# Software-pipelining the attention stage of a fused layer across chunks: next chunk's layer norm and projections inside this chunk's quantization

**Profiler page.** One profiled execution on the slowest core, in us unless ns is written; L12 is line 12 of the kernel. 1 busy time (PEld: TensorE's weight loads), 2 busy tenths in 40 slices (PEclk: granted clock), 3 DMA queues, 4 the chain that ended last, 5 costly groups with the idle time before them and its releaser, 6 DMA issues.

```text
span 10922.4 us, 60020 instructions; the slowest of 8 cores (10857.7 to 10922.4 us)
## 1 busy us (share of the span) xinstructions
PE 3718.3 (34%) x17280; PEld 1574.5 (14%) x17280; DVE 6266.1 (57%) x7717; ACT 1235.2 (11%) x1878; POOL 239.1 (2%) x445
## 2 busy tenths in 40 slices
PE   0000333333333333333234443344433434334433
PEld 0000111111111111111111111111111211111111
DVE  8999444444444444444365556755567555675556
ACT  0000111111111121111100000000000000000000
POOL 0000000000000000000000000000000000000000
PEclk9999856665555666666567666676776777767777
DMA  3111111111111111111311110011100111101110
GB/s 72 43 51 49 34 35 38 35 36 37 35 35 38 40 37 36 40 35 35 74 29 38 38 38 21 28 38 38 38 24 28 35 38 38 29 24 36 35 38 29
DMA packets 547445, 408.76 MB, mean 37 GB/s; under 512 B 479280, under 2 KB 479280, under 8 KB 546096
## 3 DMA queue, kind: packets, MB, share of 16 engines
q10 hardware_dynamic: 469184, 113.87, 5.1%
q0 software_dynamic: 51872, 189.30, 4.7%
q1 hardware_dynamic: 26064, 101.76, 3.0%
HBM read 118.53 MB, written 180.88 MB: 27 GB/s over the span
## 4 chain that ended last, share of the span: by engine, by line
DVE 49%; DMA 16%; PE 14%; issue 7%; DVEq 6%; ACT 4%; ACTq 4%; SPq 0%; POOLq 0%; PEldq 0%; POOL 0%
DVE bfar L278 10%; DVE bfar L271 10%; DMA bfar<-hqs 8%; PE ps L455 7%; DVE ps L262 3%; DVE ps L265 3%; DVE bfar L267 3%; DVE far L254 3%; DVEq L282 3%; DVE bfar L287 2%; DMA hqs<-bfar 2%; ACT bfar L538 2%; DVE bfar L783 2%; PE ps L746 2%; PE ps L769 2%
## 5 line engine op out<-in xcount | busy, mean ns | idle before, releaser
L455 PE MATMUL ps<-bfar 128*128 128x512 bf16 x3072 | 726.0, 403 | 2622.8 <-DMA bfar<-xn1s 2622.8
L278 DVE SCALAR_TENSOR_TENSOR bfar<-ps,bfar 128x1024 bf16<-128x1024 f32 (+2 forms) x1232 | 1500.5, 1218 | 95.8 <-issue 4.3
L769 PE MATMUL ps<-bfar 128*128 128x512 bf16 (+1 forms) x3072 | 770.9, 421 | 1365.8 <-ACT bfar L758 1365.8
L271 DVE SCALAR_TENSOR_TENSOR bfar<-ps,bfar 128x1024 bf16<-128x1024 f32 (+2 forms) x924 | 1125.5, 1218 | 71.3 <-issue 2.6
L831 PE MATMUL ps<-bfar 128*128 128x512 bf16 x2816 | 724.0, 405 | 1277.9 <-DMA bfar<-hqs 1277.9
L746 PE MATMUL ps<-bfar 128*128 128x512 bf16 (+1 forms) x3072 | 762.7, 418 | 668.8 <-DVE far L851 265.4
L851 DVE TENSOR_TENSOR far<-far,ps 128x1024 f32<-128x1024 f32 x64 | 78.2, 1221 | 1317.5 <-PE ps L831 1120.0
L455 PEld LDWEIGHTS ps<-bfar 128*128 128x128 bf16 x3072 | 313.5, 102 | 3034.7 <-issue 2760.4
L633 PE MATMUL ps<-bfar 128*128 128x512 bf16 x1024 | 352.8, 521 | 928.5 <-DVE far L652 660.7
L470 DVE CAST bfar<-ps 128x512 bf16<-128x512 f32 x384 | 265.9, 693 | 700.8 <-PE ps L455 700.8
L783 DVE TENSOR_TENSOR bfar<-ps,bfar 128x2816 bf16<-128x2816 f32 x64 | 197.9, 3092 | 746.3 <-PE ps L769 546.9
(11 more groups left out here) (67 smaller groups left out, 3219.6 us busy)
## 6 DMA issues: line engine op xcount, KB each, us to landing
hqs<-bfar POOLq DMA_DIRECT2D x64, 704.0 KB, 3.4
far<-x SPq DMA_DIRECT2D x64, 512.0 KB, 6.4
x1s<-far POOLq DMA_DIRECT2D x64, 512.0 KB, 2.9
far<-x1s SPq DMA_DIRECT2D x64, 512.0 KB, 6.6
out<-far POOLq DMA_DIRECT2D x64, 512.0 KB, 3.3
xn1s<-bfar POOLq DMA_DIRECT2D x64, 256.0 KB, 2.3
aos<-bfar POOLq DMA_DIRECT2D x64, 256.0 KB, 2.3
xqs<-bfar POOLq DMA_DIRECT2D x64, 256.0 KB, 2.3
```

Of the source, the lines that this page charges most:

```text
L271: e.scalar_tensor_tensor(out=g, in0=u, scalar=t, in1=g, op0=ALU.is_gt, op1=ALU.add)
L278: e.scalar_tensor_tensor(out=g, in0=u, scalar=t, in1=g, op0=ALU.is_gt, op1=ALU.add)
L455: last = e.matmul(ps[:, col:col + 512], lhs_fn(k), rhs_fn(k), start=(k == 0), stop=(k == 7))
L769: last = e.matmul(ps[:, ns:ns + nw], bfv(F_XQT + k * CHUNK + t * 128, [[1, 128]]), bfv(WUQ + k * FI + ns, [[1, nw]]), start=(k == 0), stop ...
```

**Starting point.**

| what | value |
|---|---|
| time, median of 3 runs | 10948.51 us (10934.01 to 10960.38) |
| the profiled execution: time | 10923.96 us |
| its span, slowest core (core 4) | 10922.4 us (cores 10857.7 to 10922.4) |
| mean granted TensorE clock, core 4 | 0.699 |
| busy share PE / PEld / DVE / ACT / POOL | 34% / 14% / 57% / 11% / 2% |
| chain that ended last | DVE 49%, DMA 16%, PE 14%, issue 7%, DVEq 6%, ACT 4%, ACTq 4% |

**Task.**

```python
# x: [32, 2048, 1024]; per sequence, 16 heads of 64, windows of 128
x = x + attn(layernorm(x))
x = x + ffn(layernorm(x))

def attn(x):
    q = x @ wq
    k, v = split(x @ wkv, 2)
    # each window of 128 queries sees its own 128 keys (causal)
    # and all 128 of the window before (zeros before the first)
    sim = einsum('bwid,bwjd->bwij', qw, kw) * 64 ** -0.5
    attn = softmax(where(causal, neg, sim))
    return einsum('bwij,bwjd->bwid', attn, vw) @ wo + bo

def ffn(x):
    gate, y = fp4_linear(x, w_gate), fp4_linear(x, w_up)   # 1024 -> 2816
    return fp4_linear(silu(gate) * y, w_down)              # 2816 -> 1024

def fp4_linear(x, w):
    return einsum('bsk,nk->bsn', fp4_quant_dequant(x), fp4_quant_dequant(w))

def fp4_quant_dequant(x):          # blocks of 16 along the last dim
    scale = maximum(max(abs(xb)) / 6, 1e-12)
    idx = searchsorted(MID, abs(xb / scale))   # 7 thresholds
    return GRID[idx] * sign(xb) * scale
```

**Change tried.** The x buffer is doubled, and the load of a chunk is issued a chunk ahead. The loop over chunks is cut into functions: `emit_ln1` (first layer norm), `emit_s2` (transposes), `make_projs` (the projections, in groups), `emit_windows` and `emit_tail`. In the tail of chunk c, all four Wo products and residual adds now come first, then the first layer norm of chunk c+1, and then four rounds of second layer norm and quantization of chunk c. Behind the first of these layer norms the transposes of chunk c+1 are issued, and behind each quantization six of its 24 projections. The projections are evacuated by ScalarE (activation with Copy) and no longer by VectorE. The scratch of the quantization moves from PSUM column 2048 to column 0. To make room in SBUF, an unused buffer is dropped and some offsets move.

```diff
-F_U = 67584
-F_G = 70400
-F_SGN = 73216
-F_SG = 76032
-F_H = 78848
-F_XQ = 81664
-F_XQT = 82688
-F_HQT = 86784
-NBF = 87808
+F_G = 67584
+F_SGN = 70400
+F_SG = 73216
+F_H = 76032
+F_XQT = 78848
+F_HQT = 82944
+F_XQ = 82944
+NBF = 83968
 
 X_SB = 0
-XN2 = 4096
-OUTB = 5120
-AM = 7168
-SC = 7344
-RC = 7520
-LNS = 7696
-RS = 7704
-NF32 = 7744
+OUTB = 8192
+AM = 9216
+SC = 9392
+RC = 9568
+LNS = 9744
+RS = 9752
+NF32 = 9768
...
-        ce = {"v": 0, "a": 0, "gc": 0, "tw": 0, "tw2": 0, "wo": 0, "vres": 0}
-        for c in range(n_chunks):
-            new_seq = (c % cps == 0)
+        ce = {"tw": 0, "tw2": 0, "wo": 0, "vres": 0, "s2gq": 0,
+              "carry": 0, "pdone": 0}
+        ce_hist = []
+        lbases = {}
+
+        def emit_s1_load(cc):
+            guards = ce_hist[cc - 2] if cc >= 2 else (0, 0, 0)
             lbase = sL.take(TPC * 16)
-
-            def s1_load(e, c=c, gv=ce["v"], ga=ce["a"]):
-                e.wait_ge(sV.h, gv)
-                e.wait_ge(sA.h, ga)
+            lbases[cc] = lbase
+            xoff = X_SB + (cc % 2) * 4096
+
+            def s1_load(e, cc=cc, guards=guards, xoff=xoff, lbase=lbase):
+                e.wait_ge(sL.h, lbase - TPC * 16)
+                e.wait_ge(sV.h, guards[0])
+                e.wait_ge(sA.h, guards[1])
+                e.wait_ge(sG.h, guards[2])
                 for t in range(TPC):
                     e.dma_start(
-                        out=fv(X_SB + t * DM, [[1, DM]]),
-                        in_=x_d[c * CHUNK + t * 128:
-                                c * CHUNK + (t + 1) * 128, :]
+                        out=fv(xoff + t * DM, [[1, DM]]),
+                        in_=x_d[cc * CHUNK + t * 128:
+                                cc * CHUNK + (t + 1) * 128, :]
                     ).then_inc(sL.h, 16)
             p.on("sync", s1_load)
+
+        def emit_ln1(cc):
+            xoff = X_SB + (cc % 2) * 4096
+            lbase = lbases[cc]
             for t in range(TPC):
...
+            ce["s2gq"] = sG.n
+
+        def emit_s2(cc):
             tpre1 = sT.n
             tw = sT.take(8 * 16)
             ce["tw"] = tw
 
-            def s2(e, gq=gq, wg=ce["wo"], tpre1=tpre1):
+            def s2(e, gq=ce["s2gq"], wg=ce["wo"], tpre1=tpre1):
                 e.wait_ge(sG.h, gq)
                 e.wait_ge(sP.h, wg)
                 e.wait_ge(sT.h, tpre1)
...
                         out=bfv(A_XNT + k * CHUNK, [[1, CHUNK]]),
                         in_=xn1s[:, k * 128:(k + 1) * 128]).then_inc(sT.h, 16)
             p.on("scalar", s2)
-
+            return tw
+
+        def emit_carry(cc):
+            new_seq = (cc % cps == 0)
             carry_done = sV.take(1)
-
-            def s3_carry(e, new_seq=new_seq):
+            ce["carry"] = carry_done
+
+            def s3_carry(e, new_seq=new_seq, pdone=ce["pdone"]):
+                e.wait_ge(sA.h, pdone)
...
-                ev_n = sV.take(1)
-
-                def ev(e, col=col, dst_off=dst_off, pw=pw):
-                    e.wait_ge(sP.h, pw)
-                    if isinstance(dst_off, tuple):
-                        dst = bfv(dst_off[0], [[65, 8], [1, 64]])
-                        src = bass.AP(ps, col, [[4096, 128], [64, 8], [1, 64]])
-                    else:
-                        dst = bfv(dst_off, [[1, 512]])
-                        src = ps[:, col:col + 512]
-                    e.tensor_copy(out=dst, in_=src).then_inc(sV.h, 1)
-                p.on("vector", ev)
-                evac_hist.append(ev_n)
-                slot[0] ^= 1
...
+        def make_projs(cc, tw):
+            jobs = []
             for woff, base, pitch in ((A_WQ, A_QT, 512), (A_WK, A_KT, 640)):
                 for m in range(8):
                     dsto = base + m * pitch + (128 if base == A_KT else 0)
-                    proj(lambda k, woff=woff, m=m:
-                         bfv(woff + k * DM + m * 128, [[1, 128]]),
-                         lambda k: bfv(A_XNT + k * CHUNK, [[1, CHUNK]]),
-                         dsto, first)
-                    first = False
+                    jobs.append((
+                        (lambda k, woff=woff, m=m:
+                         bfv(woff + k * DM + m * 128, [[1, 128]])),
+                        (lambda k: bfv(A_XNT + k * CHUNK, [[1, CHUNK]])),
+                        dsto))
             for t in range(TPC):
                 for half in range(2):
-                    proj(lambda k, t=t: bfv(A_XNT + k * CHUNK + t * 128,
-                                            [[1, 128]]),
-                         lambda k, half=half: bfv(A_WV + k * DM + half * 512,
-                                                  [[1, 512]]),
-                         (A_VT + (1 + t) * 1040 + half * 520, "v"), False)
-            proj_done = sV.n
-
+                    jobs.append((
+                        (lambda k, t=t: bfv(A_XNT + k * CHUNK + t * 128,
+                                            [[1, 128]])),
+                        (lambda k, half=half: bfv(A_WV + k * DM + half * 512,
+                                                  [[1, 512]])),
+                        (A_VT + (1 + t) * 1040 + half * 520, "v")))
+            state = {"slot": 0, "first": True}
+            evac_hist = []
+
+            def emit_group(lo, hi, tw=tw):
+                for j in range(lo, hi):
+                    lhs_fn, rhs_fn, dst_off = jobs[j]
+                    col = PS_MM0 if state["slot"] == 0 else PS_MM1
+                    bank_guard = (evac_hist[-2] if len(evac_hist) >= 2
+                                  else None)
+                    pw = sP.take(1)
+                    first = state["first"]
+                    state["first"] = False
+
+                    def mm(e, col=col, bank_guard=bank_guard, first=first,
+                           lhs_fn=lhs_fn, rhs_fn=rhs_fn, tw=tw,
+                           carry_done=ce["carry"], vres_g=ce["vres"]):
+                        if first:
+                            e.wait_ge(sT.h, tw)
+                            e.wait_ge(sV.h, carry_done)
+                            e.wait_ge(sV.h, vres_g)
+                        if bank_guard is not None:
+                            e.wait_ge(sA.h, bank_guard)
+                        for k in range(8):
+                            last = e.matmul(ps[:, col:col + 512], lhs_fn(k),
+                                            rhs_fn(k), start=(k == 0),
+                                            stop=(k == 7))
+                        last.then_inc(sP.h, 1)
+                    p.on("tensor", mm)
+                    ev_n = sA.take(1)
+
+                    def ev(e, col=col, dst_off=dst_off, pw=pw):
+                        e.wait_ge(sP.h, pw)
+                        if isinstance(dst_off, tuple):
+                            dst = bfv(dst_off[0], [[65, 8], [1, 64]])
+                            src = bass.AP(ps, col,
+                                          [[4096, 128], [64, 8], [1, 64]])
+                        else:
+                            dst = bfv(dst_off, [[1, 512]])
+                            src = ps[:, col:col + 512]
+                        e.activation(out=dst, in_=src,
+                                     func=AF.Copy).then_inc(sA.h, 1)
+                    p.on("scalar", ev)
+                    evac_hist.append(ev_n)
+                    state["slot"] ^= 1
+                if hi == len(jobs):
+                    ce["pdone"] = sA.n
+            return emit_group
+
+        def emit_windows(cc):
...
+        def emit_tail(cc, tw2):
+            xoff = X_SB + (cc % 2) * 4096
+            has_next = (cc + 1 < n_chunks)
+            wo_pws = []
...
+            ce["wo"] = sP.n
+            ce["vres"] = vres_vqs[-1]
+            emit_pg = None
+            if has_next:
+                emit_carry(cc + 1)
+                emit_ln1(cc + 1)
+            for t in range(TPC):
+                emit_ln(fv(xoff + t * DM, [[1, DM]]), fv(OUTB, [[1, DM]]),
                         bfv(A_JNK, [[1, DM]]))
+                if t == 0 and has_next:
+                    tw_n = emit_s2(cc + 1)
+                    emit_pg = make_projs(cc + 1, tw_n)
                 qdone = emit_quant(fv(OUTB, [[1, DM]]),
                                    fv(OUTB, [[16, 64], [1, 16]]),
                                    bfv(F_XQ, [[16, 64], [1, 16]]), DM,
-                                   uoff=PS_SIMA, gguard=sG.n)
+                                   uoff=PS_AVS, gguard=sG.n)
                 sG.take(16)
 
-                def g_st2(e, c=c, t=t, vq2=qdone):
+                def g_st2(e, cc=cc, t=t, vq2=qdone):
                     e.wait_ge(sV.h, vq2)
                     e.dma_start(
-                        out=xqs[c * CHUNK + t * 128:
-                                c * CHUNK + (t + 1) * 128, :],
+                        out=xqs[cc * CHUNK + t * 128:
+                                cc * CHUNK + (t + 1) * 128, :],
                         in_=bfv(F_XQ, [[1, DM]])).then_inc(sG.h, 16)
```

(91 more changed lines are left out.)

**After the run.** The edit saved 6.8% of the run time.

| | before | changed |
|---|---|---|
| median of 8 runs | 10947.58 us (10912.49 to 10990.72) | 10205.28 us (10181.58 to 10229.03) |
| ratio | | 0.932 (95% interval 0.9301 to 0.9338) |
| profiled execution: time, slowest core | 10923.96 us, core 4 | 10207.85 us, core 5 |
| its attention stage (start 1157 us) | ends at 5374.5 us | ends at 4642.2 us |

A forecast was written before the change was run, and what follows sets the result against it. Attention was taken as bound by one serial chain per chunk, with no engine full. 74.3 - 18 - 6 = 50.3 us, x 15 = 755 us less, and 18 us for the last Wo row: 10948 - 737, so 10212 us, within 10110 to 10340.

The forecast's parts named there:

- Three stretches leave the serial chain, 74.3 us a chunk: Attention, 15 of 16 chunks: x load (8.7 us), transpose with its store (15.1) and projections (50.5) leave the chain, 74.3 us.
- The layer norm only moves: Attention chain: the next chunk's first layer norm, 26.7 us, changes its place and saves nothing.
- Four Wo in a row cost 18 us a chunk: Attention tail: three of four Wo, before under a quantization, now stand in a row; 6 us each, 18 us.
- ScalarE's first six evacuations delay the second round by 6 us: Attention tail: first six projections, evacuated before the next layer norm, end at 28 to 30 us against 24; 6 us lost.
- The FFN keeps its time: FFN stage, after attention: claimed to keep its time, as does the preparation.
- the sum of 50.3 us a chunk: Attention, net gain per chunk: 74.3 - 18 - 6 = 50.3 us, x 15 = 755 us less.
- The way to a slower kernel that I named: Quantization: VectorE's PSUM passes stretched 1.2 us by ScalarE and TensorE traffic, 770 us given back, 10980 us; slower 0.03.
- The milder way: Projections stay at the low clock, first group 8 us longer, 120 us in all: 10330 us; no chance given.

**Why the prediction was right, and where its terms were off.**

The forecast was 10212 us; 10205.28 us was measured. The main cause of the gain is that the 24 projections of the next chunk run under the quantization of this one. With only that undone, so that they wait for the last quantization, the kernel took 0.9945 of the time before instead of 0.932: 684 of the 742 us are gone again. Some 70 of these at most, by an estimate, come from a lower pace of TensorE on the two slowest cores, told of at the end: the period grew by 47.1 us on core 1 and by 42.5 on core 5, and 42.5 x 15 is still 640 us. Undoing one part does not add up with the others, since the costs below stay.

- *Three stretches leave the serial chain, 74.3 us a chunk.* Right in kind, and too large by some 4 us. The stretches are the x load (8.7 us), the store and transpose (15.1) and the projections (50.5). The chunk that I read was among the longest: it repeated after 268.2 us, while the mean of 15 is 263.5 us. Its 24 projections took 46.8 us from the first evacuation to the end of the last, against 42.6 us on average, since TensorE's granted clock fell within it and two thirds of its evacuations came at the slower pace; in 10 of the core's 16 chunks none did (the rows below). The stretches were therefore worth about 70 us. The load's share was confirmed: with the load alone put back on the chain the period grew from 213.3 to 221.9 us. The transpose's share was not tested by itself; the trace of the changed kernel shows it inside the first round, issued from 2666.2 to 2676.4 us, with TensorE starting at 2678.3.
- *Not in the sum:* the start of the windows. Before, the first mask came 2.9 us behind the last evacuation; now the windows' first products are made while VectorE still quantizes, and the mask follows at once. That gave 3 us a chunk back. These products go to PSUM columns from 2048 on, which the quantization's scratch held before and leaves free now; the move was not tested by itself.
- *The layer norm only moves.* It took 26.7 us and takes 28.8: ScalarE's table load for the square root (1.28 us) now falls into it and no longer into the first quantizing round, and the copies of the previous window's keys and values (0.9 us) stand in front of it, where before VectorE made them while it waited. The copies are a cost of about 0.9 us, the table load only changed its place.
- *Four Wo in a row cost 18 us a chunk.* The size was right: the row alone, put into the kernel before, cost 17.0 us a chunk (ratio 1.0249). From one add to the next it is 7.3, 5.6 and 7.3 us in one chunk of the changed kernel, of which 1.1 us were in the rounds before as well. The granted clock over this stretch was 0.80 on average, against 0.59 when TensorE made one Wo under a quantization.
- *ScalarE's first six evacuations delay the second round by 6 us.* It was 5.1 us: the round took 29.1 us and the others 24.1. With three projections in the first group it took 24.2 to 24.4 us, and the kernel 0.9263 of before.
- *The FFN keeps its time:* 5547.9 and 5563.9 us.

So the sum of 50.3 us a chunk met the measured 50.2 us partly by luck: some 4 us too much for the projections and 1 us for the copies stood against 3 us left out at the windows and about 1 us too much in each of the two costs. The error was one of sampling: one chunk was read for a number that is multiplied by 15. Multiplied out, 50.2 x 15 - 17 for the last chunk's Wo row gives 736 us. The chunk that was read, in the kernel before (core 4): the start of its projections and the rest, at two granted clocks (the column before the last two):

```profile
3065.60:3078.00 12.40, 12.40 (x59) 5.61 (x58) 4.84 (x7) 0.00 (x0) 0.00 (x0) 1.00 0.00 0
3078.20:3111.20 33.00, 32.21 (x123) 13.16 (x121) 11.08 (x16) 0.00 (x0) 0.00 (x0) 0.81 0.00 0
```

The way to a slower kernel that I named, VectorE's passes over PSUM stretched by ScalarE's evacuations beside them, did not come. In the second round ScalarE evacuates at 2698.2 to 2708.3 us while TensorE writes the next projections. The pass at 2702.0 and the three from 2703.3 on have evacuations beside them and take 1.22 us each, as in the kernel before (VectorE's timeline, then ScalarE's, changed kernel):

```profile
2702.03 1.23 DVE L270 TENSOR_SCALAR bfar<-ps 128x1024 bf16<-128x1024 f32 x1
2703.33 3.82 DVE L274 SCALAR_TENSOR_TENSOR bfar<-ps,bfar 128x1024 bf16<-128x1024 f32 x3
```

```profile
2702.52 0.60 ACT L514 ACTIVATE bfar<-ps 128x512 bf16<-128x512 f32 x1 [3.27 <-PE ps L498]
2704.25 0.60 ACT L514 ACTIVATE bfar<-ps 128x512 bf16<-128x512 f32 x1 [1.13 <-PE ps L498]
```

Over the attention stage of core 5, 241 such passes overlap an evacuation and 399 do not; the longest of all takes 1.234 us. The Trainium skill says so too, in "PSUM — Partial Sum Buffer", section "Specifications (TRN2)": ScalarE and VectorE reach PSUM in parallel at full rate as long as they do not meet in a bank. The quantization's scratch (columns from 0) and the projections' banks (from 3072) are apart here, and the trace agrees with its 1.22 us.

The milder way, projections that stay at the low clock and a first group 8 us longer, did not come either: the first group's evacuations come 1.7 to 1.8 us apart in the chunk of the changed kernel that was read (core 5), and the second round starts 5.1 us late.

Which engine evacuates is part of the cause, though no gain in itself. With the evacuation back on VectorE and all else as in the changed kernel, the time was 0.9858 of before: TensorE filled its two banks and stood still for 22 us until the quantization was over, and a group of six cost VectorE about 10 us, not 6 x 0.69.

**What to carry to other kernels.**

When a stage is a serial chain with two half-idle engines, look for work of the next iteration to lay under the longest single-engine stretch, and give its PSUM banks an engine that is not the one it is laid under: an in-order queue that is busy for 17 us holds TensorE after as many tiles as there are banks. Price what the reordering takes out of the shadow (here the Wo row, 17 us a chunk) with the part alone in the old kernel, and read repeated stretches as means over all iterations. The first group behind a late start should be smaller than the others.

**What the runs showed of the hardware.**

TensorE made the projections at two paces. At the higher one an evacuation comes every 1.73 us, that is 216 ns a matmul; at the lower one every 2.10 us, 263 ns. Both stand in both kernels, so the cut into groups alone does not decide it. In the kernel before, with blocks of 192 matmuls, core 0 has no step of 2.10 us between evacuations and core 4 has 66 of 345; in the changed kernel, with groups of 48 and pauses of about 12 us, core 1 has 5 and core 3 of the same die 108. The clearest case is the kernel with the projections put back behind the quantization. The same block, on core 1 and on core 3 of one die, from the first evacuation to the last:

```profile
2500.00:2547.30 47.30, 47.26 (x184) 19.55 (x182) 0.00 (x0) 13.75 (x23) 0.00 (x0) 0.83 0.00 1
```

```profile
2488.60:2528.80 40.20, 40.11 (x184) 17.89 (x182) 0.00 (x0) 13.72 (x23) 0.00 (x0) 0.99 0.00 1
```

The granted clock was 0.83 on core 1 and 0.99 on core 3, and the block took 47.3 and 40.2 us. The lower pace is not one of the two levels of 1.2 and 2.4 GHz; 216 / 263 = 0.82 of full. The Trainium skill, "TensorE: Matmul & The Clock Gate", section "Seeing it yourself", tells of a peak-current limiter that holds a whole die at 13/16 of its clock. The measured 0.82 agrees with 13/16 = 0.81; that it takes the whole die does not fit here, since core 3 ran at 0.99 while core 1, on the same die, ran at 0.83. What sets the lower pace, and on which cores, was not tested. Off the chain it costs little: the changed kernel's period is 212.3 us on core 1 and 214.4 on core 3.
